# A selective-scan and cross-attention kernel: TensorE's jobs gathered in every second unit, and the images of B brought by DMA

## Chip, cores and metric

The kernel runs on one core of a Trainium2 chip. The metric is the device time of one execution in microseconds (us); lower is better.

## The reference

Two blocks follow each other, all in float32. The first (L0) is a stack of four Mamba layers over 16 sequences of 64 + 512 tokens: the 64 tokens are a projection of `ctx_768` put ahead of `x`. The second (L1) is one cross-attention block with an MLP. Cut to what matters here, a layer of the first block is:

```python
xz = einsum('bsd,ed->bse', rmsnorm(h), ip_w)            # D=256 -> 2*512
xi, z = split(xz)
xi = silu(conv4(xi) + cb)                               # 4 taps along the sequence
dt, Bm, Cm = split(einsum('bse,fe->bsf', xi, xp_w))     # 16 + 16 + 16 columns
dt = softplus(einsum('bsr,er->bse', dt, dtp_w) + dtp_b)
dA = exp(dt[..., None] * -exp(A_log))                   # 512 channels x 16 states
dBu = dt[..., None] * Bm[:, :, None, :] * xi[..., None]
h_t = dA_t * h_{t-1} + dBu_t                            # the scan, along the sequence
y = (einsum('bes,bs->be', h_t, c_t) + xi * Dp) * silu(z)
h = h + einsum('bse,de->bsd', y, op_w)
```

## The kernel before

**Phases and steps.** The prefix phase (`pre`, 8 steps) handles the 64 context tokens of all 16 sequences, in two halves, through four layers. Then come four blocks of four sequences. In each, the main phase runs 16 steps (four layers by four sequences, 512 tokens each), and then the attention block of those four sequences. A *step* is one sequence in one layer. It has 64 scans, one for each pair of a channel chunk (4 chunks of 128 channels, `c`) and a state (16); two scans make a *unit*, so a step has 32 units, `v` = 0 to 31.

**What a unit is on each engine.** TensorE (PE) makes the inputs dt·x·B of the two scans (`make_input`, 16 matmuls on line 563, into one of two pairs of PSUM banks), from `dtxT` (dt·x turned) and `diagB` (B spread on diagonals, one image of 128 x 512 for each of 8 pairs of states). VectorE (DVE) runs the two scans (line 1220). ScalarE (ACT) has made their decays three units ahead (lines 894 and 897). GpSimd (POOL) multiplies the two scanned states by C (`product`, line 1445; C is broadcast to all partitions in `Crep` by DMA from `c_rows`). TensorE adds them into the output (`sum_pair`, line 582, transposes of 64 x 64 that accumulate; at the first unit of a chunk also the transposes of line 576).

**Order within a unit on TensorE** (`body`): the inputs of unit v + 1, which wait for the scans of unit v - 1 (only two pairs of banks); the sum of unit v - 4; then the *jobs* of the tables `PRE_PE` and `MAIN_PE`. Where the sum begins a new chunk, it stands behind the jobs. Each other engine has its own table (`MAIN_ACT`, `MAIN_DVE`, `MAIN_POOL` and so on; DVE's is keyed by scan, 2v and 2v + 1). The tables are written out by hand; an entry `("z1.0", 1)` in unit v of step n is part 0 of job z1 for step n + 1.

**The jobs** are matmuls of the full 128 rows, which write to one of two job banks (`MAIN_BANK`); a job waits until the bank's last job was read. `xi0` to `xi3` and `z0` to `z3` (input projection, two parts each), `xp` (dt, B, C; four parts), `bT` (turns xp's result, from which ACT copies B into `xbc`), `dt0` to `dt3` (dt projection, 33 rows), `dxT0` to `dxT3` (turn dt·x), `yt0` to `yt3` (turn the output), `out0`, `out1` (output projection, four parts each), `ms` (mean square). ACT reads most of them out; DVE reads `xi` (three taps of the convolution: `tap00` to `tap32`, line 1250), `yt` (`gate`, line 1255), `out` (`res`, line 1260) and `ms` (`norm`, line 1230). In `MAIN_PE` 30 of the 32 units have jobs.

**B's images** are made on GpSimd: `diag` (line 1454) multiplies a constant diagonal by a broadcast of `xbc`, eight times in the last eight units of a step, each once the inputs that read the old image are made.

**SyncE (SP)** issues every DMA in one queue, in the order written: at each step the saved states and convolution tails (`kept`), weights of the next layer, the store of C's rows and the four loads of `Crep`.

**Between two blocks** the last MLP jobs (`down`, line 832) are interleaved with units of the next block's steps -2 and -1 (`NEXT_AT`), which prepare its step 0.

Of the kernel before, what the change touches and what calls it, by code (L numbers as in the profile page):

```python
# [1740 lines left out]
```

## Time and profile before

| | |
|---|---|
| median of 3 runs | 8187.27 us (8179.34 to 8187.66) |
| the profiled execution | 8192.45 us |
| its span, first to last instruction | 8190.5 us |
| busy | PE 7500.0, DVE 6520.6, POOL 6376.4, ACT 5866.5 us |
| granted TensorE clock, mean | 0.978 of full speed |

The span is one execution as the hardware profiler took it. Busy time is the union of an engine's instructions; an engine that is not the bottleneck may idle at no cost. "<-issue" means that an engine waited for nothing that the profile shows. Line numbers are those of the kernel above.

### The profile page before, as it was taken

The page shows a single profiled execution, that of the slowest core. Times are in us where ns is not written, and L with a number is a line of the kernel's source. Part 1 is how long each engine was busy: PE and PEld are TensorE (multiplying, and loading weights), DVE is VectorE, ACT ScalarE, POOL GpSimd, SP SyncE. Part 2 cuts the span into 40 slices and gives each one's busy share as a digit, 9 for nine tenths or more (in the row PEclk, how much of TensorE's full clock was granted, in tenths as well). Part 3 has the DMA queues.
Part 4 walks back from the last instruction along what each step waited for, and adds up shares of the span by engine and source line. Part 5 has one row for each costly group of instructions (what it writes and reads, how often), then busy time and mean ns, then how long its engine had stood idle before and what let it go on. Part 6 is the DMA issues. An engine that isn't in the chain of part 4 may idle for free. (4 is left out here: it accounts for less than half of the span.)

```text
span 8190.5 us, 204523 instructions
## 1 busy us (share of the span) xinstructions
PE 7500.0 (92%) x86656; PEld 5200.0 (63%) x86656; DVE 6520.6 (80%) x6490; ACT 5866.5 (72%) x10937; POOL 6376.4 (78%) x3556
## 2 busy tenths in 40 slices
PE   7888799999989899999988899999988899999989
PEld 4666466666664566666664666666664666666655
DVE  4888799999984499999983599999973699999972
ACT  5776687878774578787764678877764687778753
POOL 5886399999991499999980599999980699999970
PEclk8998899999999999999999999999999999999999
DMA  1111111111110111111110111111110111111110
GB/s 60 52 53 60 43 52 50 64 46 50 46 48 27 43 63 49 50 46 50 52 42 27 58 50 46 50 46 60 56 38 21 54 50 46 50 59 57 46 39 11
DMA packets 133325, 391.29 MB, mean 48 GB/s; under 512 B 49580, under 2 KB 78188, under 8 KB 95552
## 3 DMA queue, kind: packets, MB, share of 16 engines
q1 hardware_dynamic: 132416, 378.22, 13.1%
q8 instruction: 687, 11.26, 0.6%
q14 instruction: 222, 1.82, 0.1%
HBM read 364.93 MB, written 13.24 MB: 46 GB/s over the span
## 5 line engine op out<-in xcount | busy, mean ns | idle before, releaser
L1220 DVE TENSOR_TENSOR_SCAN arena<-arena,ps 128x512 f32<-128x512 f32 x4608 | 5341.5, 1205 | 606.1 <-issue 380.3
L1445 POOL TENSOR_TENSOR arena<-arena 128x1024 f32<-128x1024 f32 x2240 | 5250.6, 2365 | 428.7 <-DVE arena L1220 399.6
L563 PEld LDWEIGHTS ps<-arena 64*128 64x128 f32 x36864 | 2334.3, 190 | 1338.3 <-issue 750.5
L897 ACT ACTIVATE arena<-arena,rate 128x511 f32<-128x511 f32 (+1 forms) x4608 | 3036.3, 710 | 43.3 <-DVE arena L1220 43.0
L563 PE MATMUL ps<-arena 64*128 64x128 f32 x36864 | 2759.6, 286 | 266.9 <-DVE arena L1220 260.9
L582 PE MATMUL ps<-csts,arena 64*128 64x64 f32 x35840 | 1516.1, 223 | 27.8 <-POOL arena L1445 27.8
L582 PEld LDWEIGHTS ps<-csts,arena 64*128 64x128 f32 x35840 | 1432.3, 140 | 40.7 <-POOL arena L1445 33.7
L621 PE MATMUL ps<-arena 128*128 128x512 f32 x1152 | 633.3, 650 | 144.8 <-DVE arena L1250 137.8
L1454 POOL TENSOR_TENSOR arena<-csts,arena 128x512 f32<-128x512 f32 x576 | 603.1, 1049 | 81.1 <-ACT arena L1022 81.1
L894 ACT ACTIVATE arena<-arena 128x2 f32<-128x2 f32 x2048 | 405.4, 198 | 326.7 <-DVE arena L1220 319.5
L661 PE MATMUL ps<-arena 128*128 128x512 f32 x1120 | 604.1, 636 | 15.6 <-DVE arena L1255 7.7
L1250 DVE SCALAR_TENSOR_TENSOR ps<-arena,ps 128x512 f32<-128x512 f32 x576 | 425.8, 739 | 218.8 <-ACT ps L984 217.5
L626 PE MATMUL ps<-arena 128*128 128x512 f32 x1120 | 585.6, 629 | 8.9 <-DVE arena L1250 4.8
L974 ACT ACTIVATE arena<-arena 128x3 f32<-128x3 f32 x256 | 51.6, 202 | 689.1 <-PE ps L621 677.2
L1476 POOL TENSOR_TENSOR arena<-arena 128x512 f32<-128x512 f32 x288 | 370.9, 1288 | 166.3 <-ACT arena L1037 122.6
L690 PE MATMUL ps<-arena 128*128 128x512 f32 (+2 forms) x896 | 389.6, 577 | 2.5 <-ACT arena L1082 1.9
L621 PEld LDWEIGHTS ps<-arena 128*128 128x128 f32 x1152 | 190.2, 194 | 287.1 <-DVE arena L1250 188.5
L1468 POOL TENSOR_TENSOR arena<-arena 128x512 f32<-128x512 f32 x64 | 81.7, 1277 | 368.5 <-ACT arena L951 368.5
L1411 DVE TENSOR_TENSOR arena<-ps,arena 128x256 f32<-128x256 f32 x64 | 27.2, 425 | 394.1 <-PE ps L832 394.1
L642 PE MATMUL ps<-arena 33*128 33x512 f32 x576 | 314.2, 626 | 7.6 <-ACT arena L1030 7.6
L1030 ACT ACTIVATE arena<-ps 128x512 f32<-128x512 f32 x288 | 171.9, 597 | 177.7 <-PE ps L642 173.1
L1500 POOL TENSOR_TENSOR arena<-arena 128x512 f32<-128x512 f32 x32 | 40.8, 1275 | 327.0 <-ACT arena L1172 327.0
(118 smaller groups left out, 7014.6 us busy)
## 6 DMA issues: line engine op xcount, KB each, us to landing
arena<-c_rows SPq DMA_DIRECT2D x288, 1024.0 KB, 4.8
arena<-ip_x SPq DMA_DIRECT2D x20, 512.0 KB, 4.4
arena<-ip_z SPq DMA_DIRECT2D x20, 512.0 KB, 4.1
arena<-op_w SPq DMA_DIRECT2D x20, 512.0 KB, 3.8
hT<-xT SPq DMA_DIRECT2D x16, 512.0 KB, 3.7
arena<-w SPq DMA_DIRECT2D x8, 1024.0 KB, 5.2
out<-arena SPq DMA_DIRECT2D x64, 128.0 KB, 1.7
arena<-xp_w SPq DMA_DIRECT2D x20, 160.0 KB, 2.5
```

Source lines behind the costliest of these rows:

```text
L563: i = nc.tensor.matmul(o, dtxT[half[h], c, b, :], diagB[half[h], pair, b, :].rearrange("p (i s) -> p i s", s=Q), start=True, stop=True)
L582: i = nc.tensor.matmul(acc[:, h, b * 64:(b + 1) * 64], hs[half[h], place(n, v) + s, b * P:(b + 1) * P], eye[half[h], half[h]], start=False ...
L621: i = nc.tensor.matmul(o, ipx[:, k, c * P:(c + 1) * P], xn[:, k, :], start=k == 0, stop=k == KD - 1)
L626: i = nc.tensor.matmul(o, ipz[:, k, c * P:(c + 1) * P], xn[:, k, :], start=k == 0, stop=k == KD - 1)
L661: i = nc.tensor.matmul(o, opw[:, k, c * P:(c + 1) * P], zs[:, m % ZS, k, :], start=k == 0, stop=k == KI - 1)
L690: last = nc.tensor.matmul(o, lhs, rhs, start=i == 0, stop=i == len(parts) - 1)
L894: nc.scalar.activation(dA[:, g % RING:g % RING + 2, 0:1], carried[:, n % 2, g:g + 2].unsqueeze(2), ACT.Copy)
L897: nc.scalar.activation(o, i, ACT.Exp, scale=rate[:, ph.layer(n), g:g + 1]).then_inc(decay.sem, 1)
L1220: nc.vector.tensor_tensor_scan(hs[:, place(n, v) + g % 2, :], dA[:, g % RING, :], pair[:, g % Q::Q], 1.0 if ph.main() else 0.0, ALU.mult, ...
L1250: i = nc.vector.scalar_tensor_tensor(o, w, taps[:, c, k:k + 1], acc_c, ALU.mult, ALU.add)
L1445: nc.gpsimd.tensor_tensor(hs[:, a:a + 2, :], hs[:, a:a + 2, :], Crep[:, 2 * pair:2 * pair + 2, :], ALU.mult).then_inc(prod.sem, 1)
L1454: nc.gpsimd.tensor_tensor(diagB[:, pair, :, :].rearrange("p b (i s) -> p b i s", s=Q), eye64.unsqueeze(1).unsqueeze(3).broadcast_to(shape) ...
```

## The change

1. In the main phase TensorE takes the jobs of units v and v + 1 together in each even unit v, and none in odd ones (`span`). The prefix keeps one batch a unit.
2. All tables and banks are written anew; `dtx3` and `dxT2` move across the step's border.
3. `bT` turns only the 33 rows from row 64 on (B and a second copy of dt), not 80. `dt1` and `dt3` read that copy, on rows 64 to 96; `dt0` and `dt2` stay on rows 0 to 32. `xp` grows from 80 to 97 columns.
4. GpSimd's `diag` goes. B is stored from `xbc` onto the diagonals of a zeroed image in DRAM (`b_image`, two of 2 MB, zeroed once at the start by a memset and two DMAs): two DMAs a step, of 64 x 32 pieces of 8 bytes each. Eight DMAs a step then load the images (256 KB each, rows of 512 bytes) into `diagB`, in the order `LOADS` among the four loads of `Crep`.
5. SyncE's step is cut into `fetch` (loads, C's and B's stores), `replace` (the twelve loads) and `after`; in the main phase the load of `opw` moves behind the twelve loads. Before a block's step 0, `fetch` runs one sequence earlier in the output stores.
6. ACT's table load in `rstd` goes in the main phase (but for its first two steps); `carry` moves from unit 14 to unit 24.

```diff
-MAIN_PE = {0: [("z1.1", 1)], 2: [("z2.0", 1), ("z2.1", 1)], 3: [("z3.0", 1)], 4: [("z3.1", 1)], 5: [("yt2", -1)],
-           6: [("yt3", -1), ("xp.0", 1)], 7: [("xp.1", 1), ("xp.2", 1)], 8: [("xp.3", 1), ("dxT3", 0)], 9: [("bT", 1)],
-           10: [("dt2", 1)], 11: [("dt3", 1), ("ms", 2)], 12: [("dt0", 1)], 13: [("dt1", 1)],
...
-           30: [("dxT2", 1), ("z0.0", 2), ("z0.1", 2)], 31: [("z1.0", 2)]}
+MAIN_PE = {0: [("dxT2", 0), ("z1.0", 1), ("z1.1", 1), ("z3.0", 1), ("z2.0", 1)], 2: [("z2.1", 1), ("z3.1", 1)],
+           4: [("yt2", -1)], 6: [("yt3", -1), ("xp.0", 1), ("xp.1", 1), ("xp.2", 1), ("xp.3", 1)],
+           8: [("dxT3", 0), ("bT", 1)], 10: [("dt2", 1), ("dt3", 1)], 12: [("dt0", 1), ("ms", 2), ("dt1", 1)],
+           14: [("out0.0", -1), ("out0.1", -1)], 16: [("out0.2", -1), ("out0.3", -1)],
+           18: [("xi0.0", 2), ("xi0.1", 2), ("yt0", 0)], 20: [("dxT0", 1), ("xi1.0", 2), ("xi1.1", 2)],
+           22: [("yt1", 0)], 24: [("xi2.0", 2), ("xi2.1", 2), ("dxT1", 1)],
+           26: [("out1.0", -1), ("xi3.0", 2), ("xi3.1", 2)], 28: [("out1.1", -1), ("out1.2", -1), ("out1.3", -1)],
+           30: [("z0.0", 2), ("z0.1", 2)]}
+MAIN_DVE = {12: [("gate2", -1)], 15: [("gate3", -1)], 30: [("norm0", 2)], 35: [("res0", -1), ("norm1", 2)],
+            39: [("gate0", 0), ("tap00", 2)], 40: [("tap01", 2), ("tap02", 2)], 43: [("tap10", 2)], 47: [("tap11", 2)],
+            48: [("tap12", 2)], 49: [("gate1", 0)], 51: [("tap20", 2), ("tap21", 2)], 52: [("tap22", 2)],
+            56: [("tap30", 2)], 59: [("tap31", 2), ("res1", -1)], 63: [("tap32", 2)]}
+LOADS = [("B", 0), ("B", 1), ("B", 2), ("B", 3), ("C", 0), ("B", 4), ("B", 5), ("C", 1), ("B", 6), ("B", 7), ("C", 2),
+         ("C", 3)]
-PRE_ACT_FIRST = {2: [("yev3", -1)], 10: [("yev0", 0)], 19: [("yev1", 0)], 28: [("yev2", 0)]}
+PRE_ACT_FIRST = {3: [("yev3", -1)], 10: [("yev0", 0)], 19: [("yev1", 0)], 26: [("yev2", 0)]}
-MAIN_POOL = {3: [("dtx3", 0)], 8: [("squares", 2)], 15: [("dtx0", 1)], 18: [("carry", 1)], 22: [("dtx1", 1)], 25: [("dtx2", 1)]}
+MAIN_POOL = {7: [("squares", 2)], 18: [("dtx0", 1)], 21: [("dtx1", 1)], 25: [("dtx2", 1), ("carry", 1)],
+             29: [("dtx3", 1)]}
...
-                    pe.wait_ge(diag_ready.sem, diag_ready.at(ph, n, pair + 1))
+                    pe.wait_ge(diag_loaded[pair], ph.count(1, n, 1) * 16)
...
-                    i = nc.tensor.matmul(o, dtw[0:DR + DS + 1, c * P:(c + 1) * P], xdbl[0:DR + DS + 1, :],
-                                         start=True, stop=True)
+                    rows = slice(B_ROW, XP) if c % 2 else slice(0, DT_ROWS)
+                    i = nc.tensor.matmul(o, dtw[rows, c * P:(c + 1) * P], xdbl[rows, :], start=True, stop=True)
...
+            def span(ph, v):
+                return (0 if v % 2 else 2) if ph.main() else 1
...
-                    for m, name in events("pe_at", ph, n, v):
-                        job(ph, m, name)
+                    for u in range(v, v + span(ph, v)):
+                        for m, name in events("pe_at", ph, n, u):
+                            job(ph, m, name)
...
-                    if v >= UNITS - CU and ph.has(n, 1):
-                        diag(ph, n + 1, v - (UNITS - CU))
...
+                    await_read_of(sp, ph, m, "bT")
+                    for h in range(2):
+                        sp.dma_start(diagonal(m % 2, h), xbc[half[h], m % 2, :, :].rearrange("p b (q s) -> p (b q) s", s=Q)
+                                     ).then_inc(b_stored, 16)
+            def replace(ph, n):
+                m = n + 1
+                if m < ph.steps:
+                    sp.wait_ge(b_stored, ph.count(1, m, 1) * 32)
+                    sp.sem_inc(passed, 1)
+                    for what, k in LOADS:
+                        if what == "B":
+                            sp.wait_ge(input_ready.sem, input_ready.at(ph, n, PAIRS - CQ + k + 1))
+                            sp.dma_start(diagB[:, k, :, :], image(m % 2)[k]).then_inc(diag_loaded[k], 16)
+                        else:
+                            sp.wait_ge(prod.sem, prod.at(ph, n, UNITS - CU + 2 * k + 2))
+                            sp.dma_start(Crep[:, 4 * k:4 * k + 4, :],
+                                         c_rows[m % 2, 4 * k:4 * k + 4, :].partition_broadcast(P)).then_inc(c_loaded[k], 16)
```

## Rows read from the trace of the kernel before

**Rows 1.** Page: busy time, share of the span and instructions of each engine.

```profile
PE 7500.0 (92%) x86656; PEld 5200.0 (63%) x86656; DVE 6520.6 (80%) x6490; ACT 5866.5 (72%) x10937; POOL 6376.4 (78%) x3556
```

**Rows 2.** Windows: stretch, length, busy (instructions) by engine, PEclk, DMA share, GB/s.

```profile
1524.70:1619.10 94.40, 89.58 (x1166) 63.90 (x1163) 85.72 (x84) 75.26 (x149) 89.06 (x47) 1.00 0.18 60
2279.80:2361.70 81.90, 79.08 (x1150) 60.69 (x1146) 76.52 (x71) 66.50 (x130) 81.90 (x42) 1.00 0.13 46
409.70:515.50 105.80, 92.65 (x1164) 67.83 (x1162) 85.92 (x84) 74.41 (x113) 93.83 (x77) 0.95 0.14 45
```

**Rows 3.** Groups by line, stretch 1524.7 to 1619.1: busy, mean ns, idle before.

```profile
L1445 POOL TENSOR_TENSOR arena<-arena 128x1024 f32<-128x1024 f32 x33 | 77.2, 2357 | 5.0 <-DVE arena L1220 5.0
L1220 DVE TENSOR_TENSOR_SCAN arena<-arena,ps 128x512 f32<-128x512 f32 x64 | 74.4, 1206 | 6.7 <-issue 4.2 <-ACT arena L897 1.8 <-PE ps L563 0.6
...
L1454 POOL TENSOR_TENSOR arena<-csts,arena 128x512 f32<-128x512 f32 x8 | 8.3, 1041 | 0.0
...
L1250 DVE SCALAR_TENSOR_TENSOR ps<-arena,ps 128x512 f32<-128x512 f32 x8 | 5.9, 737 | 1.5 <-ACT ps L984 1.5
...
L1255 DVE TENSOR_TENSOR arena<-ps,arena 128x512 f32<-128x512 f32 x4 | 2.7, 673 | 0.5 <-PE ps L652 0.5
L652 PE MATMUL ps<-csts,arena 128*128 128x128 f32 x16 | 2.6, 283 | 0.0
```

**Rows 4.** Timeline of TensorE, units 0 to 3 of that step: start, length, instructions.

```profile
1526.12 1.16 PE L563 MATMUL ps<-arena 64*128 64x128 f32 x16
...
1528.76 1.16 PE L563 MATMUL ps<-arena 64*128 64x128 f32 x16
...
1530.25 1.11 PE L563 MATMUL ps<-arena 64*128 64x128 f32 x16
...
1533.70 1.16 PE L563 MATMUL ps<-arena 64*128 64x128 f32 x16
```

**Rows 5.** Timeline of VectorE in unit 20 of that step.

```profile
1582.44 0.73 DVE L1250 SCALAR_TENSOR_TENSOR ps<-arena,ps 128x512 f32<-128x512 f32 x1
1583.08 1.21 DVE L1220 TENSOR_TENSOR_SCAN arena<-arena,ps 128x512 f32<-128x512 f32 x1
1584.21 0.73 DVE L1250 SCALAR_TENSOR_TENSOR ps<-arena,ps 128x512 f32<-128x512 f32 x1
```

**Rows 6.** Timeline of ScalarE, late in a prefix step.

```profile
498.22 1.28 ACT L1033 ACT_TABLE_LOAD   x1
...
502.83 0.60 ACT L938 ACTIVATE arena<-ps 128x512 f32<-128x512 f32 x1
```

**Rows 7.** Timeline of TensorE in the same place.

```profile
503.57 1.09 PE L652 MATMUL ps<-csts,arena 128*128 128x128 f32 x4 [6.09 <-ACT arena L938]
...
505.92 2.02 PE L563 MATMUL ps<-arena 64*128 64x128 f32 x16
```

**Rows 8.** Timeline of VectorE in the same place.

```profile
508.05 1.22 DVE L1220 TENSOR_TENSOR_SCAN arena<-arena,ps 128x512 f32<-128x512 f32 x1 [7.34 <-issue]
```

**Rows 9.** Timeline of TensorE as the second block's step 0 begins.

```profile
2769.97 1.96 PE L621 MATMUL ps<-arena 128*128 128x512 f32 x4 [1.33 <-DVE arena L1250]
2775.94 1.13 PE L647 MATMUL ps<-csts,arena 128*128 128x128 f32 x4 [4.01 <-DVE arena L1250]
...
2780.42 1.65 PE L563 MATMUL ps<-arena 64*128 64x128 f32 x16
```

**Rows 10.** Line 1591 (1024 pieces of 304 bytes to DRAM), stretch 800 to 960.

```profile
DMA to landing us min/median/max: 3.3/3.4/3.5
```

**Rows 11.** DMA issues by line: count, KB each, median us to landing.

```profile
arena<-c_rows SPq DMA_DIRECT2D x288, 1024.0 KB, 4.8
...
arena<-xp_w SPq DMA_DIRECT2D x20, 160.0 KB, 2.5
```

**Rows 12.** Timeline at the start: ScalarE's first copy of B.

```profile
81.22 0.22 ACT L1022 ACTIVATE arena<-ps 128x64 f32<-128x64 f32 x1 [0.92 <-PE ps L636]
```

**Rows 13.** Timeline at the start: TensorE's first inputs.

```profile
96.55 1.86 PE L563 MATMUL ps<-arena 64*128 64x128 f32 x14 [2.73 <-ACT arena L1054]
```

More of the change, by code:

```diff
@@ L30 @@
 ZS = 3
-XP = 80
+XP = 97
+DT_ROWS = DR + DS + 1
 B_ROW = 64
@@ L43 @@
 PRE_BANK = {"out0": 1, "yt3": 0, "out1": 0, "dxT1": 0, "ms": 1, "dxT2": 0, "xi0": 0, "xi1": 1, "dxT3": 0, "xi2": 0,
-            "xi3": 1, "z0": 0, "z1": 0, "z2": 1, "z3": 1, "yt0": 0, "xp": 1, "yt1": 0, "bT": 1, "dt2": 0, "dt3": 0,
-            "dt0": 0, "dt1": 1, "yt2": 1, "dxT0": 0}
+            "xi3": 1, "z0": 0, "z1": 0, "z2": 1, "z3": 1, "yt0": 0, "xp": 1, "yt1": 1, "bT": 1, "dt2": 1, "dt3": 0,
+            "dt0": 1, "dt1": 1, "yt2": 1, "dxT0": 0}
 MAIN_BANK = {"z0": 0, "z1": 0, "z2": 0, "z3": 1, "yt2": 0, "yt3": 1, "xp": 0, "dxT3": 1, "bT": 0, "ms": 1, "dt0": 0,
-             "dt1": 0, "dt2": 0, "dt3": 0, "out0": 0, "xi0": 1, "yt0": 0, "dxT0": 0, "xi1": 1, "yt1": 0, "xi2": 1,
+             "dt1": 0, "dt2": 1, "dt3": 0, "out0": 0, "xi0": 1, "yt0": 0, "dxT0": 0, "xi1": 1, "yt1": 0, "xi2": 1,
@@ new lines @@
+PRE_ACT_FIRST = {3: [("yev3", -1)], 10: [("yev0", 0)], 19: [("yev1", 0)], 26: [("yev2", 0)]}
+PRE_ACT = {1: [("skip0", 0)], 3: [("skip1", 0)], 4: [("skip2", 0)], 7: [("sq", 1)], 8: [("rstd", 1)], 9: [("dxT2", 0)],
[4 rows of a table added]
+PRE_DVE = {9: [("gate3", -1)], 15: [("res0", -1), ("res1", -1)], 21: [("norm0", 1), ("norm1", 1)],
[3 rows of a table added]
+PRE_POOL = {2: [("dtx2", 0)], 9: [("dtx3", 0)], 28: [("dtx0", 1)], 29: [("dtx1", 1)]}
+MAIN_PE = {0: [("dxT2", 0), ("z1.0", 1), ("z1.1", 1), ("z3.0", 1), ("z2.0", 1)], 2: [("z2.1", 1), ("z3.1", 1)],
[7 rows of a table added]
@@ L89 @@
+MAIN_ACT_FIRST = {4: [("yev3", -1)], 12: [("yev0", 0)], 20: [("yev1", 0)], 28: [("yev2", 0)]}
+MAIN_ACT = {0: [("dxT2", 0)], 1: [("z1", 1)], 2: [("silu_x", 1), ("silu_z", 0)], 3: [("z2", 1)], 5: [("z3", 1)],
[4 rows of a table added]
+MAIN_DVE = {12: [("gate2", -1)], 15: [("gate3", -1)], 30: [("norm0", 2)], 35: [("res0", -1), ("norm1", 2)],
[3 rows of a table added]
 LAST_BANK = {"fq0": 1, "fm0": 1, "fv0": 1, "fq1": 1, "fm1": 1, "fv1": 1, "fq2": 1, "fm2": 1, "fv2": 1}
@@ L953, in event @@
                     o = job_bank(ph, "ms")
-                    nc.scalar.preload_act_table_set(LOG_EXP)
+                    if not ph.main() or m < 2:
+                        nc.scalar.preload_act_table_set(LOG_EXP)
                     await_done(act, ph, m, "ms")
@@ L1518, in rows, with image, diagonal @@
                 return v.rearrange("(k p) m -> p k m", p=P)
+            def image(par):
+                return b_image[par * IMAGE:(par + 1) * IMAGE].rearrange("(p b q c) -> q p b c", p=P, b=NB, q=CQ)
+            def diagonal(par, h):
+                row = IMAGE // P
+                a = par * IMAGE + h * 64 * row
+                rows_of = b_image[a:a + 64 * (row + Q)].rearrange("(i x) -> i x", i=64)
+                return rows_of[:, 0:row].rearrange("i (g c) -> i g c", c=P)[:, :, 0:Q]
             for dst, src in ((csts[:, :], cst), (avecs[:, :], avec), (rate[:, :, :], a_log), (Dall[:, :, :], d_par)):
@@ L1522, in _, with next_out, fetch @@
             sp.wait_ge(cst_ready, 1)
+            def next_out(ph, n):
+                if 1 <= n < ph.steps and ph.slot(n - 1) == ph.slots - 1:
+                    await_done(sp, ph, n - 1, "out1")
+                    sp.dma_start(opw, rows(op_w[ph.layer(n)])).then_inc(opw_loaded, 16)
             def body(ph, n):
+                fetch(ph, n)
+                if n + 1 >= 0:
+                    replace(ph, n)
+                    after(ph, n)
+            def fetch(ph, n):
                 m = n + 1
@@ L1548, in body @@
                                  ).then_inc(init_loaded, 16)
-                if 1 <= n < ph.steps and ph.slot(n - 1) == last:
-                    await_done(sp, ph, n - 1, "out1")
-                    sp.dma_start(opw, rows(op_w[ph.layer(n)])).then_inc(opw_loaded, 16)
+                if not ph.main():
+                    next_out(ph, n)
                 if m < ph.steps:
@@ L1570, in body, with after @@
                     sp.sem_inc(passed, 1)
-                    for k in range(4):
-                        sp.wait_ge(prod.sem, prod.at(ph, n, UNITS - CU + 2 * k + 2))
-                        sp.dma_start(Crep[:, 4 * k:4 * k + 4, :], c_rows[m % 2, 4 * k:4 * k + 4, :].partition_broadcast(P)
-                                     ).then_inc(c_loaded[k], 16)
+                    if ph.main() or m > 1:
+                        for k in range(CQ):
+                            sp.wait_ge(diag_loaded[k], ph.count(1, m, -1) * 16)
+                        sp.sem_inc(passed, 1)
+                    elif m == 0:
+                        sp.wait_ge(image_ready, 32)
+                        sp.sem_inc(passed, 1)
+                    await_read_of(sp, ph, m, "bT")
[6 more added lines that the diff above has]
+                    sp.wait_ge(b_stored, ph.count(1, m, 1) * 32)
+                    sp.sem_inc(passed, 1)
+                    for what, k in LOADS:
[6 more added lines that the diff above has]
+                                         c_rows[m % 2, 4 * k:4 * k + 4, :].partition_broadcast(P)).then_inc(c_loaded[k], 16)
+            def after(ph, n):
+                m = n + 1
+                if ph.main():
+                    next_out(ph, n)
                 if ph.main() and m == ph.steps:
@@ L1621, in begin @@
                 load_first_layer()
+                if not ph.main():
+                    sp.wait_ge(image_cleared, 1)
+                    for par in range(2):
+                        sp.dma_start(b_image[par * IMAGE:(par + 1) * IMAGE].rearrange("(p x) -> p x", p=P),
+                                     diagB.rearrange("p q b c -> p (q b c)")).then_inc(image_ready, 16)
             def attend(ph, then):
@@ L1649, in attend @@
                             body(then, -2)
+                        if b == 1:
+                            fetch(then, -1)
                         if b == 2:
-                            body(then, -1)
+                            replace(then, -1)
+                            after(then, -1)
             def last_step(body):
```

60 lines of the change are left out of this document (27 added, 33 removed), and 39 rows, old and new, of tables (MAIN_ACT, MAIN_DVE, MAIN_PE, PRE_ACT).

## The prediction

> **What bounds the kernel now.** I read four views in turn. First the page's busy times: no engine is full over the span, TensorE leads with 92% [rows 1], so the answer lies in the stages. Second the windows. A full main step takes 94.4 us and is the same time after time; in it TensorE is busy 89.6, GpSimd 89.1, VectorE 85.7 us [rows 2], three engines within 4 us. Third, the groups of that step: VectorE, whose 64 scans pace everything, idles 8.7 us, of which 4.8 are waits for inputs from TensorE ("issue" and L563), 1.8 for decays from ScalarE, 1.5 before taps and 0.5 before gates; GpSimd's idle time is 5.0 us before its products, released by scans [rows 3]. So the full step is a chain between TensorE and VectorE: VectorE's 85.7 us plus what it waits. Fourth, the timelines, for prices. Elsewhere the bound differs: a block's 15th step (81.9 us) is GpSimd's, busy throughout, and a prefix step lasts 105.8 with no engine above 93.8 [rows 2], because of a stall shown below.
>
> **TensorE's batches.** From the start of one unit's inputs to the next, a unit without a job takes 1.49 us, one with one job part 2.64, one with two 3.45 [rows 4]. So a part costs 0.81 and going out to the jobs and back costs 0.34 beyond it. Thirty batches become 16: 14 x 0.34 = 4.8 us of TensorE's time. That is no gain by itself, for the work also becomes lumpier: what counts is where VectorE then waits. I walk the even units. After the scans of unit v - 1, TensorE makes inputs v + 1, a sum, the batch, and inputs v + 2 to their end: 2.64 - 0.81 + 1.16 = 2.99 us plus the batch, 3.15 with both hand-overs (an estimate, 0.16). Meanwhile VectorE has four scans and the events keyed from 2v - 1 to 2v + 3. A scan with a tap behind it takes 1.13 + 0.64 [rows 5], so four scans are 4.5 us and an event adds 0.64. A turn (dxT, yt) counts 0.65 (2.6 us for four) [rows 3].
>
> - Unit 0: a turn and four parts, 3.15 + 0.65 + 3.24 = 7.0; VectorE 4.5 + 0.64: it waits 1.9.
> - Unit 2: two parts, 4.8, and TensorE starts 0.2 late: 0.5.
> - Unit 6: a turn and four parts against two events, 7.0 - 5.8: 1.2.
> - Unit 12: dt0, ms and dt1 as three parts with a chunk's transposes (0.35), 5.9 - 4.5: 1.4.
> - Unit 20: xi1 goes to xi0's bank and waits for tap02, some 1.75 us behind the turn: 3.15 + 0.65 + 1.62 + 0.35 + 1.75 = 7.5 against 4.5 + five events = 7.7: none, but near. What stands behind that wait is the sum and the inputs of unit 22, for which VectorE waits.
> - Units 4, 8, 10, 14, 16, 18, 22, 24, 26, 28, 30: TensorE's side is shorter (the closest, unit 28: 3.15 + 2.43 + 0.35 = 5.9 against 6.4).
>
> Sum 5.0 us, against 4.8 now: the switches saved are paid back as lumps. Bank waits inside a batch (z2 for ScalarE's copy of z1, dt1 for that of dt0) I price at 0 to 0.5 each.
>
> **The other waits of the step.** The 1.8 us for decays arise behind ScalarE's run of rstd, softplus, three table loads and carry. One table load goes (1.28 us, the bar of [rows 6]) and carry moves ten units back; I take the 1.8 as gone. The taps' 1.5 us: by the walk xi1 is copied 0.2 to 0.4 us after tap10 is due, xi2 and xi3 in time. I leave 0.8 for taps and gates, of 2.0. So the full step becomes 85.7 + 5.0 + 0.8 = 91.5, say 91.8 with 0.3 for the bank waits: **2.6 us less**. I give the same to the first and 15th step of a block: 15 x 4 x 2.6 = 156 us. Both ends: 0.2 a step (the first rival), and 4.4 (most of the 4.8 of the switches).
>
> **GpSimd.** The eight images cost it 8.3 us a step [rows 3]. In a full step I cost their removal at nothing: GpSimd waits for scans already. The cover is spent on a new wait: dtx3 at unit 29 must wait until TensorE has turned dtx2, now in unit 0 of the next step, some 5 us; behind it in GpSimd's queue are products 30 and 31, which TensorE's sums in units 2 and 3 need. They come some 6 and 8 us after the last scan, the sums at about 8 and 10. Without the freed 8.3 us this would hold up the sums.
>
> **B's images.** Now SyncE's queue holds ten more DMAs a step. Stores: 4096 pieces of 8 bytes. The nearest row is 1024 pieces of 304 bytes in 3.4 us [rows 10]: between 3.4 us, if bytes decide, and 13.6, if pieces do. A load of 256 KB lies between 2.5 (160 KB) and 4.8 us (1024 KB) [rows 11]. So 6 to 18 us from ScalarE's copy of B to the first image. In the main phase the copy falls in unit 8 or 9, and the first image is due before unit 0 of the next step: 22 units, at least 22 x 2.25 = 49 us. Hidden; the cover would have to shrink by 30 us. The loads of C stand behind waits for inputs made in the units before, so they lose nothing, and opw's load, moved behind the twelve, is due only half a step later. In the prefix it is 7.5 units, 17 us or more; at the very start 15.3 us (81.22 to 96.55) [rows 12, 13], and the images are zeroed (4 MB) in the 60 us before. I take pieces at half price: hidden, with 2 us once for the start; upper end 1 to 3 us for each of 8 prefix steps.
>
> The Trainium skill (DMA: Bandwidth & Descriptors, Specifications) says that a transfer under 512 bytes makes the DMA engine read, modify and write, which speaks against pieces of 8 bytes. The row of 304 bytes, 3.4 us for 1024, is itself under that size; by the row the sum stands, by the rule the stores could be slower than the row's price, and no run here shows it. It is the fourth rival.
>
> The pairing of dt2 with dt3, on different rows and banks, falls in unit 10, where TensorE has 0.4 us or more to spare, and so does bT's shortening in unit 8: nothing.
>
> **Prefix.** Late in each step ScalarE runs softplus between two table loads before it evicts yt2's source, 498.22 to 502.83 [rows 6]; TensorE stands 6.09 us, then its first work runs slower (inputs 2.02 us where 1.16 is usual [rows 4, 7], near the ratio of the lower level, 1.2 GHz, to 2.4; the granted clock of the step is 0.95 [rows 2]), and VectorE idles 7.34 us [rows 8]. In the new table that eviction (yev2) stands ahead of softplus. I take the 7.3 and, with GpSimd relieved in the same units, 0.7 more: 8 us in each of six steps, 48. Ends: 0 and 12.
>
> **Between phases.** TensorE now waits 4.01 us for the last taps, to run dxT2 ahead of a block's first inputs at 2780.42 [rows 9]. With dxT2 behind them, the inputs can follow the last xi (ended 2771.93) after z0's two parts, but VectorE still has the taps to 2775.9. Some 6 us earlier, of which unit 0's larger batch takes 2 back: 4 us, four times, 16.
>
> **Sum.** The profiled execution took 8192.45 us: 8192.45 - 156 - 48 - 16 + 2 = 7974. It lies 5.2 us over the median of the runs, so the forecast is **7970 us**.
>
> **Rivals.** (1) *Lumps.* For each pair of units take the larger of TensorE's and VectorE's work at the prices above: the sixteen pairs sum to 94.2 in the old tables and to 91.7 in the new, the 2.5 of my forecast. But TensorE's own prices sum to 91.9 in the old step, 2.3 over the 89.6 that it was busy. If all of that excess sits in old pairs that TensorE leads, the old sum is 91.9 and only 0.2 comes: 60 x 0.2 = 12, and 8187 - 12 - 48 - 16 + 2 = 8113. For it: 5.0 against 4.8 in the walk. Against it: the 1.8 us for decays and the taps lie outside the pair sums. (2) *All of the switches.* 4.4 a step gives 8187 - 264 - 62 = 7861; against it, the lumps at units 0, 6 and 12. (3) *No change in sum*: the step stays at 94.4, the prefix gains 48 but images late by 3 us in 8 prefix steps and lost bank waits take it back: about 8187. (4) *Slower: images late.* From the point where the stores take 45 us (11 ns a piece over all engines, against 3.3 in the row) the first inputs of each main step wait, and in each of 8 prefix steps they wait 30 us already: 240 - 220 = 20 us slower, 8207, and 64 us more for each further microsecond.
>
> **How the numbers follow.** Chances: forecast (7920 to 8020) 0.50, rival 1 (8020 to 8150) 0.25, rival 2 (below 7920) 0.12, rival 3 0.05, rival 4 0.08. The range 7880 to 8115 holds the first, most of rivals 1 and 2: 0.8. A change under 0.2% (16 us) can't be told from none: faster 0.87, same 0.05, slower 0.08.
>
> **What would show it.** Full steps near 91.8 us with TensorE near 85 busy and GpSimd near 81; VectorE's waits for inputs at units 1, 3, 7 and 13; no wait for decays; prefix steps near 98 without the 6 us stand; no wait of inputs (L563) for a DMA. I am wrong if a bank wait inside a batch (unit 0, 12 or 20) costs more than 2 us each step, if GpSimd's wait at unit 29 reaches the sums, or if inputs wait for an image.

## The result, and the profile after

The changed kernel takes 7963.44 us (median of 4 runs, 7956.81 to 7964.09) beside 8187.47 for the kernel before: a ratio of 0.9727 (95% interval 0.9710 to 0.9744), 2.7% faster. The forecast was 7970. Its profiled execution took 7956.81 us, its span 7955.0, 235.5 less than before; the medians are 224.0 apart, because the profiled execution of the kernel before was 5 us over its median and this one 6.6 under it. The sums by stage below are of the two profiled executions.

The page, busy time by engine (beside [rows 1]: GpSimd 569 us less, TensorE 226, ScalarE 85, VectorE 53):

```profile
PE 7273.8 (91%) x86656; PEld 5165.6 (65%) x86656; DVE 6467.8 (81%) x6490; ACT 5781.9 (73%) x10871; POOL 5807.8 (73%) x2981
```

Windows, columns as in [rows 2]: two full main steps one after the other, a block's 15th step, a prefix step.

```profile
1426.70:1518.00 91.30, 85.71 (x1164) 63.42 (x1162) 84.83 (x86) 74.03 (x146) 81.08 (x38) 1.00 0.28 86
1518.00:1610.90 92.90, 87.36 (x1162) 63.77 (x1160) 84.83 (x86) 74.03 (x146) 81.16 (x38) 0.98 0.24 72
2163.40:2248.30 84.90, 77.14 (x1136) 61.08 (x1132) 75.56 (x72) 66.97 (x131) 79.69 (x37) 0.98 0.22 65
285.20:378.60 93.40, 88.02 (x1166) 64.75 (x1164) 85.80 (x85) 71.34 (x110) 85.91 (x69) 1.00 0.31 89
```

Full steps came in two kinds. Of the 52, 22 take 91.3 to 91.5 us and 30 take 92.6 to 93.2 (mean 92.2, before 94.4); the longer kind has 1.65 us more TensorE time at a granted clock of 0.98. The 15th step is 3 us *longer* than in [rows 2] (1.5 in the last block), the prefix step 12.4 shorter. Measured from first scan to first scan, the 235.4 us are: main phases 129.3 (full steps 116, first steps 8, last steps 16, less 11 lost in the 15th), the prefix with its passage into the first block 88, the three passages between blocks 21, less 3 at the start.

VectorE's waits in the longer of the two steps; first the timeline of VectorE, then the groups by line (columns as in [rows 3]):

```profile
1524.88 4.55 DVE L1234 TENSOR_TENSOR_SCAN arena<-arena,ps 128x512 f32<-128x512 f32 x4 [2.36 <-issue]
1529.82 4.56 DVE L1234 TENSOR_TENSOR_SCAN arena<-arena,ps 128x512 f32<-128x512 f32 x4 [0.38 <-issue]
1534.88 1.22 DVE L1234 TENSOR_TENSOR_SCAN arena<-arena,ps 128x512 f32<-128x512 f32 x1 [0.51 <-issue]
...
1541.92 1.22 DVE L1234 TENSOR_TENSOR_SCAN arena<-arena,ps 128x512 f32<-128x512 f32 x1 [1.31 <-issue]
...
1556.88 1.22 DVE L1234 TENSOR_TENSOR_SCAN arena<-arena,ps 128x512 f32<-128x512 f32 x1 [1.52 <-issue]
...
1581.27 0.76 DVE L1264 SCALAR_TENSOR_TENSOR ps<-arena,ps 128x512 f32<-128x512 f32 x1 [1.89 <-ACT ps L997]
```

```profile
L1234 DVE TENSOR_TENSOR_SCAN arena<-arena,ps 128x512 f32<-128x512 f32 x65 | 74.3, 1200 | 6.1 <-issue 6.1
...
L627 PE MATMUL ps<-arena 128*128 128x512 f32 x16 | 9.5, 727 | 2.5 <-DVE arena L1264 2.5
...
L1264 DVE SCALAR_TENSOR_TENSOR ps<-arena,ps 128x512 f32<-128x512 f32 x8 | 5.9, 740 | 2.0 <-ACT ps L997 1.9
L1479 POOL TENSOR_TENSOR arena<-arena 128x512 f32<-128x512 f32 x4 | 5.1, 1286 | 5.9 <-PE ps L654 5.9
```

The scans wait five times, behind the batches of units 0, 2, 4, 6 and 12 (the wait falls on unit v + 2, whose inputs stand behind the batch), 2.4, 0.4, 0.5, 1.3 and 1.5 us, 6.1 in all for 4.8 before. The wait for decays and that of the gates [rows 3] are gone. The last row of the first fence is the one wait by which the two kinds of step differ; TensorE's timeline shows why, first in the shorter step, then in the longer:

```profile
1484.77 1.98 PE L627 MATMUL ps<-arena 128*128 128x512 f32 x4 [1.53 <-DVE arena L1264]
...
1576.09 3.58 PE L627 MATMUL ps<-arena 128*128 128x512 f32 x4 [1.51 <-DVE arena L1264]
```

xi1, in unit 20, stands 1.5 us for tap02, in every full step: TensorE idles, since the bank that xi1 writes is not yet read. In 22 steps it then runs in 1.98 us, in 30 in 3.1 to 3.7, here 3.58, partly or wholly at the lower of TensorE's two clock levels (1.2 GHz), and the taps of xi1 come that much later.

### The profile page after: what moved, and what is told of

Read it like the earlier page. It is cut to its first block and busy times, and to the rows that moved or that the text cites. A ratio compares the mean times of both kernels' runs of the same rounds, so it can differ in the third digit from the quotient of the medians.

```text
span 7955.0 us, 204886 instructions
## 1 busy us (share of the span) xinstructions
PE 7273.8 (91%) x86656; PEld 5165.6 (65%) x86656; DVE 6467.8 (81%) x6490; ACT 5781.9 (73%) x10871; POOL 5807.8 (73%) x2981
## 5 line engine op out<-in xcount | busy, mean ns | idle before, releaser
L1234 DVE TENSOR_TENSOR_SCAN arena<-arena,ps 128x512 f32<-128x512 f32 x4608 | 5258.4, 1200 | 502.2 <-issue 442.6
L909 ACT ACTIVATE arena<-arena,rate 128x511 f32<-128x511 f32 (+1 forms) x4608 | 3036.6, 709 | 14.7 <-DVE arena L1234 13.6
L569 PE MATMUL ps<-arena 64*128 64x128 f32 x36864 | 2704.3, 284 | 197.9 <-DVE arena L1234 186.0
L569 PEld LDWEIGHTS ps<-arena 64*128 64x128 f32 x36864 | 2336.7, 190 | 727.4 <-issue 406.1
L588 PE MATMUL ps<-csts,arena 64*128 64x64 f32 x35840 | 1546.8, 223 | 10.7 <-POOL arena L1459 10.3
L588 PEld LDWEIGHTS ps<-csts,arena 64*128 64x128 f32 x35840 | 1460.4, 139 | 21.5 <-POOL arena L1459 15.4
L1479 POOL TENSOR_TENSOR arena<-arena 128x512 f32<-128x512 f32 x288 | 370.3, 1286 | 621.5 <-PE ps L654 476.4
L627 PE MATMUL ps<-arena 128*128 128x512 f32 x1152 | 635.0, 678 | 204.5 <-DVE arena L1264 197.9
L668 PE MATMUL ps<-arena 128*128 128x512 f32 x1120 | 556.0, 619 | 19.2 <-ACT arena L1068 16.1
L632 PE MATMUL ps<-arena 128*128 128x512 f32 x1120 | 546.4, 612 | 9.5 <-ACT arena L1004 4.6
L627 PEld LDWEIGHTS ps<-arena 128*128 128x128 f32 x1152 | 210.6, 202 | 447.7 <-DVE arena L1264 272.1
L1471 POOL TENSOR_TENSOR arena<-arena 128x512 f32<-128x512 f32 x64 | 81.9, 1280 | 423.8 <-ACT arena L963 423.8
L632 PEld LDWEIGHTS ps<-arena 128*128 128x128 f32 x1120 | 192.3, 190 | 215.2 <-issue 138.8
L668 PEld LDWEIGHTS ps<-arena 128*128 128x128 f32 x1120 | 191.5, 190 | 186.7 <-issue 139.7
L702 PEld LDWEIGHTS ps<-arena 128*128 128x128 f32 (+1 forms) x896 | 165.2, 192 | 196.9 <-issue 194.8
```

Of the source, the lines that this page charges most:

```text
L569: i = nc.tensor.matmul(o, dtxT[half[h], c, b, :], diagB[half[h], pair, b, :].rearrange("p (i s) -> p i s", s=Q), start=True, stop=True)
L588: i = nc.tensor.matmul(acc[:, h, b * 64:(b + 1) * 64], hs[half[h], place(n, v) + s, b * P:(b + 1) * P], eye[half[h], half[h]], start=False ...
L627: i = nc.tensor.matmul(o, ipx[:, k, c * P:(c + 1) * P], xn[:, k, :], start=k == 0, stop=k == KD - 1)
L632: i = nc.tensor.matmul(o, ipz[:, k, c * P:(c + 1) * P], xn[:, k, :], start=k == 0, stop=k == KD - 1)
L668: i = nc.tensor.matmul(o, opw[:, k, c * P:(c + 1) * P], zs[:, m % ZS, k, :], start=k == 0, stop=k == KI - 1)
L702: last = nc.tensor.matmul(o, lhs, rhs, start=i == 0, stop=i == len(parts) - 1)
```

## The experiments

Each was timed beside the kernel before; "full step" is the mean of the 13 full steps of the first block, "prefix step" that of the second to fifth.

| kernel | median us | ratio to before (95%) | full step | prefix step |
|---|---|---|---|---|
| before | 8185 to 8187 | 1 | 94.4 | 105.9 |
| changed | 7963 | 0.9727 (0.9710 to 0.9744) | 92.1 | 93.5 |
| e1, batches cut | 8375 | 1.0234 (1.0219 to 1.0250) | 99.4 | 93.5 |
| e2, before + ScalarE's part | 8142 | 0.9946 (0.9931 to 0.9961) | 93.8 | 105.9 |
| e3, before + yev2 | 8181 | 0.9994 (0.9985 to 1.0004) | 94.4 | 103.5 |
| e4, changed, images on GpSimd | 8021 | 0.9798 (0.9783 to 0.9812) | 92.1 | 101.3 |
| e5, images by DMA, old tables | 8123 | 0.9925 (0.9908 to 0.9941) | 93.8 | 102.5 |
| e11, e5 with the long bT | 8151 | 0.9955 (0.9940 to 0.9970) | 94.3 | 102.8 |
| e8, fewer batches cut | 8002 | 0.9775 (0.9761 to 0.9790) | 93.3 | 93.5 |
| e6, changed, taps first | 7893 | 0.9643 (0.9628 to 0.9657) | 91.2 | 93.5 |
| e9, e6 with batches cut | 7919 | 0.9673 (0.9659 to 0.9688) | 91.8 | 93.5 |
| e7, e6, z3 later | 7895 | 0.9644 (0.9627 to 0.9660) | 91.2 | 93.5 |
| e10, e6, z2.0 and z3.1 later | 7891 | 0.9637 (0.9621 to 0.9654) | 91.2 | 93.5 |
| e12, e10, copy of z2 earlier | 7883 | 0.9629 (0.9613 to 0.9645) | 91.1 | 93.5 |

**e1: the batches cut in two, all else as changed.**

```diff
-           14: [("out0.0", -1), ("out0.1", -1)], 16: [("out0.2", -1), ("out0.3", -1)],
-           18: [("xi0.0", 2), ("xi0.1", 2), ("yt0", 0)], 20: [("dxT0", 1), ("xi1.0", 2), ("xi1.1", 2)],
+           14: [("out0.0", -1)], 15: [("out0.1", -1)], 16: [("out0.2", -1)], 17: [("out0.3", -1)],
+           18: [("xi0.0", 2), ("xi0.1", 2)], 19: [("yt0", 0)], 20: [("dxT0", 1)], 21: [("xi1.0", 2), ("xi1.1", 2)],
...
-                return (0 if v % 2 else 2) if ph.main() else 1
+                return 1
```

> The changed kernel, with each batch of the main phase cut in two: its jobs stand in units v and v + 1, 30 units with jobs as in the kernel before; all else as changed. The prediction's step (batches are paid back as lumps; what the full step gained came from the decays and the taps): TensorE 4 to 5 us busier in a full step (about 90.5), VectorE's waits for inputs split into many of 0.2 to 0.6 us with a sum of 4 to 6, the step at 91.5 to 92.5 us as in the changed kernel (mean 92.2), the time 7930 to 8000 us. Rival (the batches made the gain): the step goes back to 93.8 to 94.4, the time to 8060 to 8095 us.

Neither: slower than the kernel before. The row on VectorE that costs most:

```profile
1532.04 0.76 DVE L1264 SCALAR_TENSOR_TENSOR ps<-arena,ps 128x512 f32<-128x512 f32 x1 [5.91 <-ACT ps L997]
```

tap10 waits 5.9 us for xi1, which I had put one unit later; res0 waits 1.8 for out0.3, tap30 1.9 for xi3. Part of the 5.9 is the clock: xi1 ran at the lower level there (3.61 us for 1.98). These 9.6 us are places, not switches, so the run decides nothing; e8 and e9 ask again without them.

**e2: ScalarE's part alone, on the kernel before.**

```diff
-                    nc.scalar.preload_act_table_set(LOG_EXP)
+                    if not ph.main() or m < 2:
+                        nc.scalar.preload_act_table_set(LOG_EXP)
...
-14: [("soft", 1), ("carry", 1)]
+14: [("soft", 1)] ... 24: [("skip1", 1), ("carry", 1)]
```

GpSimd's part of `carry` moves with it, from unit 18 to 25.

> The kernel before, with the sixth point of the change alone: no table load in rstd in the main phase, and carry ten units later. The prediction's step: the 1.8 us wait for decays goes whole, the full step is 92.6 to 93.0 us, the time 8080 to 8110 us. Rival: the wait is only the last of several that end in the same place; VectorE then waits there for inputs, the step stays at 94.0 to 94.4 and the time at 8155 to 8190 us.

A third of it: 0.6 us a full step (and 3.3 in a block's first step). The wait for decays is gone, and the next event on VectorE has taken most of it over, gate0, which stood 0.5 us for yt0 before [rows 3]:

```profile
1572.00 0.69 DVE L1256 TENSOR_TENSOR arena<-ps,arena 128x512 f32<-128x512 f32 x1 [1.72 <-PE ps L652]
```

In the changed kernel yt0 stands a unit earlier, in unit 18's batch, and both waits are gone; that the place of yt0 did it was not tried alone.

**e4: the images back on GpSimd, in the changed kernel** (its `diag` as before; no stores and loads of B).

> The changed kernel with B's images made on GpSimd again, eight products in the last eight units of a step, and no DMA for them. The prediction's step (the freed 8.3 us pay for the new wait at dtx3): GpSimd's 81.1 + 8.3 us of work and its 5.9 us wait for dxT2 come to 95.3 us, over the step of 92.2, so GpSimd becomes the bound: full steps of 95 to 96 us, VectorE held up by sums that wait for products, the time 8110 to 8200 us. Rival (the cover is still there, images on GpSimd cost nothing): full steps of 92.2 us, the time 7955 to 7990 us. In the prefix GpSimd's 85.9 us become 94: prefix steps of 94.5 to 97 us by either.

The rival is right for the full step: 92.1 us. The time, 8021, lies between both ranges, because the prefix step is 101.3 us where I expected 94.5 to 97 either way. My sum of 95.3 added a wait to the work, but the wait for dxT2 ends at a fixed event, and a later GpSimd waits less, 2.45 (e4, second row) for 5.87 us (changed, first row):

```profile
1520.14 1.28 POOL L1479 TENSOR_TENSOR arena<-arena 128x512 f32<-128x512 f32 x1 [5.87 <-PE ps L654]
...
1474.68 1.29 POOL L1488 TENSOR_TENSOR arena<-arena 128x512 f32<-128x512 f32 x1 [2.45 <-PE ps L653]
```

In the prefix the images cost 7.8 us a step, of the 8.4 that eight of them take there. In the window of one prefix step GpSimd (fifth of the busy times) idles 7.8 us, mostly in hand-overs of 0.14, and TensorE waits 4.7 us for its products:

```profile
297.10:398.00 100.90, 91.61 (x1168) 67.14 (x1166) 85.80 (x84) 71.58 (x110) 93.11 (x76) 0.94 0.20 63
```

**e3: in the prefix, yev2 ahead of softplus alone, on the kernel before.**

```diff
-PRE_ACT_FIRST = {2: [("yev3", -1)], 10: [("yev0", 0)], 19: [("yev1", 0)], 28: [("yev2", 0)]}
+PRE_ACT_FIRST = {2: [("yev3", -1)], 10: [("yev0", 0)], 19: [("yev1", 0)], 26: [("yev2", 0)]}
```

> The kernel before, with one entry moved: in the prefix, the eviction yev2 stands in unit 26, ahead of softplus, instead of unit 28. The theory now (GpSimd is the next bound of a prefix step; with its images the changed kernel's prefix step is about 101 us, GpSimd busy without a break): the 6.1 us stand of TensorE goes, the six steps fall from 105.9 to 100.5 to 101.5 us and no further, the time is 8150 to 8165 us. Rival (the prediction's sum: the stall is worth 7.3 or more, GpSimd 0.7): steps of 98 to 98.6 us and 8137 to 8145 us.

Less than even that: the stand of 6.1 us [rows 7] is gone, the first step is 4.3 us and the next four 2.4 us shorter, and the two steps behind them 3.5 and 5.7 longer; the whole time can't be told from no change. TensorE's waits in the step from 294.2 to 397.3, by line (us in total, times, longest), and its window:

```profile
PE ps L582 <- POOL arena L1445: 3.4, 4, 1.2
PE ps L647 <- POOL arena L1476: 2.8, 2, 2.6
```

```profile
294.20:397.30 103.10, 92.49 (x1166) 66.86 (x1164) 85.87 (x84) 73.71 (x112) 93.67 (x77) 0.97 0.19 63
```

What was a wait for ScalarE is now one for GpSimd: for products and for dtx.

**e5: the images by DMA and the pairing, with all tables of before; e11: the same with bT turning 97 rows.**

```diff
-                    rows = slice(B_ROW, XP)
+                    rows = slice(0, XP)
```

> B's images by DMA and the pairing of dt alone: the changed kernel with all tables, banks and batches of the kernel before (one batch a unit, dtx3 in unit 3, table load in rstd). The prediction's step (the images are worth nothing in a full step, 0 to 1 us in a prefix step): full steps of 94.2 to 94.5 us, prefix steps of 105 to 106, the time 8165 to 8195 us. Rival (GpSimd's 89 of 94.4 us paced the step after all): full steps of 92 to 93.5 us, the time 8050 to 8140 us.

> The kernel of e5 (images by DMA, old tables), with bT turning all 97 rows again in place of 33. The theory (the 0.65 us that e5 gained in a full step are bT's: its 33 rows run beside the inputs without a switch, and neither the images nor the pairing gave anything there): full steps of 94.2 to 94.5 us, the time 8145 to 8165 us. Rival (the images gave it, through GpSimd): full steps of 93.6 to 93.9 us and e5's time, 8115 to 8130 us.

In e5 the full step falls to 93.8, between the two forecasts (the time, 8123, lies in the rival's range, since the prefix and the last steps gain too); e11 takes 0.5 of the 0.65 back. So it is bT that pays most, in full steps, not the images; the last 0.15 is not told apart. In TensorE's timeline the transposes of 33 rows (e5, first fence) run among the inputs, those of 97 rows (e11) between them:

```profile
1530.87 0.37 PE L568 MATMUL ps<-arena 64*128 64x128 f32 x1
1530.95 0.41 PE L642 MATMUL ps<-csts,arena 33*128 33x33 f32 x2
1531.08 0.38 PE L568 MATMUL ps<-arena 64*128 64x128 f32 x2
```

```profile
1533.89 0.66 PE L587 MATMUL ps<-csts,arena 64*128 64x64 f32 x16
1534.48 0.72 PE L642 MATMUL ps<-csts,arena 97*128 97x97 f32 x4
1535.13 1.16 PE L568 MATMUL ps<-arena 64*128 64x128 f32 x16
```

The Trainium skill (TensorEngine Tiling (Array Packing), Key Properties) says that a change of the tiling mode drains TensorE, and that tiles work side by side within one. The rows agree in so far as the turns of 33 rows overlap the inputs and those of 97 do not, and e11 against e5 puts a price on it: 0.5 us a step for two changes and the longer turn together.

In the prefix e5 gains 3.4 us a step while the 6 us stand remains.

**e6: the changed kernel without xi1's stand.**

```diff
-           18: ..., 20: [("dxT0", 1), ("xi1.0", 2), ("xi1.1", 2)],
+           18: ..., 20: [("xi1.0", 2), ("xi1.1", 2), ("dxT0", 1)],
-            39: [("gate0", 0), ("tap00", 2)], 40: [("tap01", 2), ("tap02", 2)], 43: [("tap10", 2)],
+            39: [("tap00", 2), ("tap01", 2), ("tap02", 2), ("gate0", 0)], 43: [("tap10", 2)],
```

> The changed kernel, with the three taps of xi0 ahead of gate0 on VectorE, and xi1 ahead of dxT0 in TensorE's batch of unit 20 (ScalarE's two evictions in the same order). The theory (xi1 waits 1.5 us for tap02 in every full step, and in more than half of them runs at the lower clock behind that stand; VectorE then waits 0.3 or 1.9 us for tap10): the stand shrinks under 0.9 us, no xi1 at the lower clock, all full steps at 90.5 to 91.3 us, the time 7880 to 7925 us. Rival (the wait moves: dxT0 now waits for gate0's read of its bank, and inputs behind it): full steps of 91.8 to 92.8 us, the time 7945 to 7985 us.

As the theory has it: all 52 full steps take 91.2 to 91.5 us, and the kernel is 0.9% faster than the changed one. The stand is 1.05 us, a little over what I expected; behind it xi1 runs at the higher level:

```profile
1475.80 1.98 PE L627 MATMUL ps<-arena 128*128 128x512 f32 x4 [1.05 <-DVE arena L1264]
```

```profile
1419.10:1510.30 91.20, 85.69 (x1162) 63.61 (x1160) 84.94 (x85) 74.05 (x146) 81.09 (x38) 1.00 0.28 86
```

**e8 and e9: the batches cut again.** e8 is the changed kernel with only those batches cut whose results nobody awaits within two units (27 units with jobs for 16); e9 is e6 with the same cuts, and out1's parts in units 26 to 28.

> The changed kernel with its batches cut in two once more, but only those whose results nobody awaits within two units: xi0 to xi2, yt0, yt1, out0.2 and out0.3 stay where the changed kernel has them; 27 units with jobs for 16. The prediction's step (switches and lumps cancel): TensorE 3 to 4 us busier, VectorE's waits for inputs 4.5 to 5.5 us in place of 6.1, full steps of 91 to 92.6 us, the time 7930 to 8000 us. Rival (the batches are what made the gain): full steps of 93.5 to 94.5 us, the time 8030 to 8085 us.

> The kernel of e6 (taps ahead of gate0, xi1 ahead of dxT0) with its batches cut in two as in e8, but with out1 placed so that res1 need not wait for it: 27 units with jobs for 16, beside e6 the only difference. The theory (switches and lumps cancel; of e8's 93.3 us a step 2.0 were VectorE's wait for out1, which is a place and not a switch): VectorE's waits for inputs 5.0 for e6's 6.1 us, its own work 0.7 us more, full steps of 90.7 to 91.5 us beside e6's 91.2, the time 7870 to 7915 us. Rival (more batches cost time by themselves): full steps of 92.3 us or more, the time 7945 us or more.

e8 fell between the two, and the row on VectorE says why: res1 waits for out1, which I had again put a unit late (first row). 93.3 less 2.0 is what e9 should show, and it shows 91.8. There tap00 waits 0.7 us for xi0 (second row); in e6 it does not wait.

```profile
1519.28 0.69 DVE L1274 TENSOR_TENSOR hT<-ps,hT 128x512 f32<-128x512 f32 x1 [2.01 <-PE ps L668]
...
1478.62 1.55 DVE L1264 SCALAR_TENSOR_TENSOR ps<-arena,ps 128x512 f32<-128x512 f32 x2 [0.71 <-ACT ps L997]
```

```profile
1423.70:1515.60 91.90, 87.77 (x1159) 64.17 (x1158) 85.58 (x86) 74.10 (x145) 81.06 (x38) 1.00 0.29 88
```

Against e6 the cuts cost 0.6 us a step and 26 us in all, between my theory's bound and the rival's. TensorE is 2.1 us busier for 11 more batches, 0.19 each; VectorE 0.6 busier, since its run of scans is broken more often; its waits for inputs are 5.4 us for 6.1. These two cancel, so the 0.6 us are the wait of tap00: TensorE, with more batches, comes 0.6 us later to xi0, where e6 has no time to spare. Whether another place for xi0 would save it was not tried.

**e7, e10, e12: the lumps of units 0 to 4.**

```diff
e7:  0: [("dxT2", 0), ("z1.0", 1), ("z1.1", 1), ("z2.0", 1)], 2: [("z2.1", 1), ("z3.0", 1)], 4: [("z3.1", 1), ("yt2", -1)]
e10: 0: [("dxT2", 0), ("z1.0", 1), ("z1.1", 1), ("z3.0", 1)], 2: [("z2.0", 1), ("z2.1", 1)], 4: [("z3.1", 1), ("yt2", -1)]
e12: as e10, and
- 2: [("silu_x", 1), ("silu_z", 0)], 3: [("z2", 1)],
+ 2: [("silu_x", 1), ("silu_z", 0), ("z2", 1)],
```

> The run before, and z3's two parts a batch later: z3.0 from unit 0 to unit 2, z3.1 from unit 2 to unit 4, where TensorE stood 1.1 us before yt2. The theory (the waits of VectorE at the batches are lumps, 0.81 us a part): the wait at unit 2 falls from 2.35 to about 1.5, that of unit 6 stays near 0.5, so 0.5 to 0.9 us a step less than the run before, some 30 to 50 us in all. Rival (what is taken out of one lump comes back in the next, z3.1 delays yt2 and the gate): within 10 us of the run before.

> The kernel of e6, with z2.0 moved from unit 0 to unit 2 and z3.1 from unit 2 to unit 4, ahead of yt2: the batch of unit 0 loses the part that must wait for ScalarE's copy of z1, and z3.0 stays there. The theory (in e7 the lump kept its length since without z3.0 TensorE stood 0.84 us for that copy): VectorE's wait at unit 2 falls from 2.35 to 1.2 to 1.6 us, full steps of 90.2 to 90.8 us, the time 7840 to 7880 us. Rival (it comes back at unit 4 or 6, where ScalarE's copy of z2 is awaited): full steps of 91.0 to 91.4 us, the time within 12 us of e6's.

> The kernel of e10, with ScalarE's copy of z2 moved ahead of the decays that stood between it and the second table load (MAIN_ACT unit 2 in place of unit 3), 1.3 us earlier. The theory (the three lumps of units 0 to 6 end together in yt2, which waits for that copy: what e7 and e10 took from unit 0 came back there): TensorE's stand of 1.19 us before yt2 goes, VectorE's wait at unit 6 falls from 1.63 to 0.4 to 0.7, the waits at units 2 and 4 stay at 1.25 and 0.4, full steps of 90.0 to 90.5 us, the time 7830 to 7860 us. Rival (the later decays hold VectorE up, or the wait moves to unit 8): full steps of 91.0 us or more, the time within 12 us of e10's 7891.

The rival held in all three: full steps of 91.2, 91.2 and 91.1 us. In e7 VectorE's wait at unit 2 stays 2.35, for TensorE stands 0.84 us at z2.0, until ScalarE's copy of z1 (first row, to 1426.53) has freed the bank:

```profile
1425.95 0.58 ACT L1004 ACTIVATE arena<-ps 128x512 f32<-128x512 f32 x1
...
1426.58 1.12 PE L632 MATMUL ps<-arena 128*128 128x512 f32 x2 [0.84 <-DVE arena L1234]
```

(VectorE's scan, which the row names, ended at the same time; the code waits for the bank alone.) In e10 the lump does shrink, 2.36 to 1.25, and what it loses comes back at unit 6, 0.51 to 1.63 (VectorE's timeline):

```profile
1426.43 4.55 DVE L1234 TENSOR_TENSOR_SCAN arena<-arena,ps 128x512 f32<-128x512 f32 x4 [1.25 <-issue]
1431.37 4.55 DVE L1234 TENSOR_TENSOR_SCAN arena<-arena,ps 128x512 f32<-128x512 f32 x4 [0.39 <-issue]
1437.55 1.22 DVE L1234 TENSOR_TENSOR_SCAN arena<-arena,ps 128x512 f32<-128x512 f32 x1 [1.63 <-issue]
```

In e12 yt2 no longer waits for the copy of z2, but right behind it the transposes of the new chunk wait 1.14 us for yev3 (L950), which stands behind two decays in ScalarE's queue; ScalarE (fourth of the busy times) has been busy 14.68 of the 14.80 us since the step began:

```profile
1433.22 0.47 PE L582 MATMUL ps<-csts,arena 64*128 64x64 f32 x8 [1.14 <-ACT arena L950]
```

```profile
1418.40:1433.20 14.80, 13.68 (x164) 9.52 (x161) 13.17 (x13) 14.68 (x24) 12.61 (x6) 1.00 0.39 136
```

The three waits sum to 3.25 us in the changed kernel, 3.24 in e7, 3.27 in e10 and 3.16 in e12, however TensorE's parts are dealt. By these rows the stretch ends where ScalarE's queue gets through two silus and two table loads; a run with less work on ScalarE there, which would show it, was not made.

## Why the prediction was right, and where it was not

The time was within 0.1% of the forecast, but as a sum of misses that cancel: 27 us too much for the main phases, 44 too little for the prefix and the passages between phases (of the profiled executions). That it came so close is luck; the direction and the order of the size are not.

- **Full steps.** Forecast 91.8, measured 91.3 and 92.9. Term by term in the shorter kind: VectorE's waits for inputs 6.1 (forecast 5.0 and 0.3 for banks), taps 0.3, decays and gates none (forecast 0.8 for taps and gates), its own work 84.8 (forecast 85.7 unchanged; that its run of scans is broken 6 times instead of 14 explains only a part, for e8 has 9 such waits and 85.6). The places of the walk were right (batches of units 0, 2, 6, 12; a small wait behind unit 4 came besides), though the prediction's list of signs names the waiting units 1, 3, 7 and 13 where the walk's own inputs v + 2 give 2, 4, 8 and 14. Two causes were not: the lumps at units 0 to 4 end, as the rows of e7, e10 and e12 have it, with ScalarE's copies and not with TensorE's parts, and **the step that failed is unit 20, "none, but near"**: xi1's bank wait was seen, but not that TensorE may fall to its lower level behind the stand. It cost 1.0 us a full step on the mean, and 70 us in all with the first, 15th and last steps (e6). Nearly all of it is the clock: where xi1 runs at the higher level behind the same stand, the step is only 0.1 us longer than in e6.
- **"The switches saved are paid back as lumps."** Nearly: e9 against e6 gives 0.6 us a step for 11 of the 14 batches, all of it at xi0, and 0.19 and not 0.34 us of TensorE's time for each. The rest of the step's gain came from elsewhere, as the walk had it: decays, gates and taps, which the new places free (read from the rows; only e2 and e6 try a part of it alone). The 1.8 us for decays were counted as gone for two reasons, the table load and carry; these alone give 0.6 (e2), and the rest, by the row of gate0, needed yt0's new place. Rival 2 (4.4 us from the switches) has its answer there.
- **First and 15th step.** The first gained 2.0 of the 2.6. The 15th, on which 10 of the forecast's 156 us lay, lost 2.7 on the mean: its waits for inputs rise from 5.3 to 9.3 us (before, then changed):

```profile
L1220 DVE TENSOR_TENSOR_SCAN arena<-arena,ps 128x512 f32<-128x512 f32 x65 | 74.5, 1203 | 5.3 <-issue 4.2 <-PE ps L563 0.6 <-ACT arena L897 0.4
...
L1234 DVE TENSOR_TENSOR_SCAN arena<-arena,ps 128x512 f32<-128x512 f32 x65 | 73.6, 1198 | 9.3 <-issue 9.3
```

  There VectorE has fewer events between the batches, and without ms between them dt1 stands for the copy of dt0. The inputs behind it run at the lower level (TensorE's timeline; in the last block the granted clock stays at 1.00 and the step takes 83.3 us):

```profile
2199.22 0.69 PE L650 MATMUL ps<-arena 33*128 33x512 f32 x1 [0.84 <-ACT arena L1044]
...
2200.91 1.78 PE L569 MATMUL ps<-arena 64*128 64x128 f32 x14
```

  With the old tables it takes 81.2 us (e5), with e9's cuts 82.5. The last step, for which nothing was forecast, gained 3.9 us (100.6 to 96.7 on the mean), and as much in e5. GpSimd's images, one step earlier, may be what delayed it; but e4, which puts them back, gives back only 1.8 (98.5), and single last steps of one kernel differ by 2 us and more, so the cause stays open.
- **GpSimd.** "Worth nothing in a full step" holds (e4). The wait of dtx3 came, 5.9 us, but the sentence that the freed 8.3 us pay for it is wrong: the wait shrinks as GpSimd gets later.
- **Prefix.** Here a size was off by a mechanism: "7.3 for the stall and 0.7 for GpSimd" took the stall for the only bound. GpSimd stood right behind it. Each alone is worth little: yev2 in front of softplus 2.4 us in four steps and nothing in all (e3), the images by DMA 3.4 (e5), all the new tables of the prefix with the images on GpSimd 4.6 (e4). The tables and the images together give 12.4. How much of that is yev2 and how much the rest of the new tables was not tried.
- **Between phases.** 4 us each was forecast; 5.8, 8.1 and 7.0 came between the blocks, and 313.6, 311.6 and 311.5 us in e4, as in the changed kernel, against 320.8, 320.6 and 321.2 in e5: it is the tables, as the prediction says (and not the batches: 312.4, 312.5 and 311.6 in e1).
- **B's images** were hidden throughout: no wait of inputs (L569) ends with a DMA, and e4, without these DMAs, has the same full step. The stores land 4.9 to 6.2 us after issue (forecast 3.4 to 13.6 for all pieces, here 2048 a store); copy of B to the second landing is 7.1 us, and the first image is then asked for 33 us later. Row of the stores in the step from 1518:

```profile
DMA to landing us min/median/max: 4.9/5.6/6.2
```

  The two overlap: 6.9 us after the first issue all 4096 pieces have landed. That is 1.7 ns a piece of 8 bytes, against 3.3 for pieces of 304 [rows 10], both with the fixed part of a landing in it: bytes don't decide, and a piece costs nothing extra for being small. The rule of the Trainium skill (DMA: Bandwidth & Descriptors, Specifications), that a transfer under 512 bytes is read, modified and written, was the prediction's argument for the fourth rival; these rows show no price of it. The start came 3 us later as forecast (2), but not by the images: in e5 and e11, which have them, the first scan comes at 94.3 and 96.5 us, for 98.7 before, and in e4, which has not, at 100.0 for 101.8.
- **The pairing and bT: "nothing".** bT's 33 rows are worth 0.5 us a step in the old tables (e11). The pairing by itself was not tried.
